# A two-layer decoder with routed experts: layer 0's rows are routed and sent in four groups, and its expert blocks are numbered as rows fill them

## The chip, the cores and the metric

The kernel runs on one core of a Trainium2 chip. The core has five engines with queues of their own: TensorE (PE, matrix products), VectorE (DVE), ScalarE (ACT), GpSimd (POOL) and SyncE (SP, here only for transfers). They meet through semaphores. The metric is the device time of one execution in microseconds; the median of three runs is taken.

## The reference, cut to what matters

Both layers run attention over the rows themselves, attention over a context, and a mixture of experts. There are 2048 rows of 256 numbers. The change is in the experts of layer 0: each row goes to the best 2 of 8 experts, each expert being two matrices (256 x 1024 and 1024 x 256) with a gelu between them.

```python
x_flat = x.reshape(B * T, C)                                 # the normed rows
router_probs = jax.nn.softmax(x_flat @ router_w.T, axis=-1)
top_k_probs, top_k_idx = jax.lax.top_k(router_probs, TOP_K)  # TOP_K = 2
top_k_probs = top_k_probs / (top_k_probs.sum(axis=-1, keepdims=True) + 1e-08)
cw = (jax.nn.one_hot(top_k_idx, E) * top_k_probs[..., None]).sum(axis=1)
for e in range(E):                                           # E = 8
    h = new_gelu(x_flat @ w1[e].T + b1[e])
    output = output + cw[:, e:e + 1] * (h @ w2[e].T + b2[e])
```

## The kernel before, in words

The rows lie in SBUF as 16 tiles `xs` of 128 rows; four tiles are a group. The kernel is a chain of stages, each a block of instructions for every engine; at the end of a stage its semaphores are cleared and all engines meet, so no engine enters the next stage early. Layer 0 has four stages: `linear_attention`, `softmax_attention`, `route` and `gelu_blocks`. Layer 1 has attention, attention with a first part of its routing inside (`head_attention`), the rest of the routing (`dispatch`) and its blocks (`silu_blocks`).

`route` does layer 0's routing in one go. A loop over the four groups norms the rows (statistics on VectorE, the inverse deviation on POOL, `norm_apply` on VectorE), turns them on TensorE, copies the turned rows and the rows themselves on ScalarE, and computes logits on TensorE. VectorE takes the row maximum off. After the loop, VectorE works on all 16 tiles at once: softmax, the best two per row (`max`, `match_replace`), normalised weights `rw`, and the choice `sel`. Two matrix products on TensorE count, for each row, the chosen rows ahead of it. Then `plan_vector` (L1370 and on) adds the counts of the tiles in order, gives each expert as many blocks of 256 rows as it needs, expert after expert, and writes the place of each row's two copies (`place`, L1411). After that it writes the owner of each block and the shares `pw`. POOL, which waited for `place`, sends the rows to DRAM (`sent_rows`) with 32 scatters (L1530), one for each tile and choice. Beside the scatters runs the bias path: TensorE turns the weights of a group (L1664, `pt`), ScalarE copies them (`cwT`), TensorE multiplies them with the experts' second biases (L1670), and VectorE adds the result to `xs` (L1602), tile by tile, with two PSUM buffers. POOL's wait for all scatters ends the stage.

`gelu_blocks` works through 23 blocks of 256 rows: 20 are filled, and the number is fixed. SP loads a block's rows (L1736, L1739), TensorE turns them, and four units of 12 + 12 matmuls follow for each block. The first matrix of unit u + 2 is multiplied before the second of unit u. After the first product VectorE adds the bias (L1790). Each expert's weights are 8 pieces, kept as two bf16 halves. The pieces of experts 0 to 3 were loaded and split during `linear_attention`. The other 32 are loaded and split by POOL during the blocks (L1765, L1771, L1773), in the order of the experts. At the first unit of a block TensorE waits for all pieces up to those of the block's expert; the counter started at 2:

```python
if u % UB == 0:
    pe.wait_ge(M["s"]["w_lo"], e * 8 + 10)
```

Layer 1's routing already works in rounds, through helpers that take a group of rows, rank them by counting matmuls (`route_counts`), open blocks for the experts whose open block is full (`route_ends`), and write places (`route_keys`, `route_places`). In `dispatch` these run next to the scatters of earlier rounds (`route_send`, L2098).

Of the kernel before, what the change touches and what calls it, by code (L numbers as in the profile page):

```python
# [6 lines left out]
P = 128  # L7
# [50 lines left out]
def norm_buffers(sb, pre):  # L58
    return dict(st=sb(f"{pre}_st", [P, TG, 6]), mv=sb(f"{pre}_mv", [P, TG, 2]), ve=sb(f"{pre}_ve", [P, TG]),
                rs=sb(f"{pre}_rs", [P, TG]), xn=sb(f"{pre}_xn", [P, TG, C]), junk=sb(f"{pre}_junk", [P, 2]))  # L60
# [714 lines left out]
def head_attention(nc, K, xs, W, ctx_dram, R, M, w_dram):  # L775
# [9 lines left out]
    with ExitStack() as ctx:  # L785
# [32 lines left out]
        L = route_scratch(lambda n, s, d=F32: sb("route_" + n, s, d))  # L818
# [128 lines left out]
        def _(pool):  # L947
# [410 lines left out]
def plan_buffers(sb, pb, NE):  # L1358
    return dict(pre=sb("pre", [P, NT, NE]), cnt=sb("cnt", [P, NE]), more=sb("more", [P, NE, NT]), nb=sb("nb", [P, NE]),
                e0=sb("e0", [P, NE]), e1=sb("e1", [P, NE]), base=sb("base", [P, NE]), k1=sb("k1", [P, NT, NE]),  # L1360
                k2=sb("k2", [P, NT, NE]), key=sb("key", [P, NT, NE]), p8=sb("p8", [P, NT, 8]), eq=sb("eq", [P, NT, NE]),
                eq2=sb("eq2", [P, NT, NE]),
                past=sb("past", [1, 64, NE]), owner=sb("owner", [1, 64]),
                before=pb("before", [P, NT * NE]), per_tile=pb("per_tile", [P, NT * NE]))


def plan_vector(dve, S, L, K, M, NE):

    n = [0]

    def link(op):
        n[0] += 1
        op.then_inc(S["plan"], 1)
        dve.wait_ge(S["plan"], n[0])

    def over_tiles(ap):
        return ap.unsqueeze(1).to_broadcast([P, NT, NE])  # L1380

    per_tile = L["per_tile"][:].rearrange("p (t e) -> p t e", e=NE)
    dve.wait_ge(S["counted"], 1)
    link(dve.memset(L["pre"][:, 0, :], 0.0))
    for t in range(1, NT):
        link(dve.tensor_tensor(L["pre"][:, t, :], L["pre"][:, t - 1, :], per_tile[:, t - 1, :], ALU.add))
    link(dve.tensor_tensor(L["cnt"][:], L["pre"][:, NT - 1, :], per_tile[:, NT - 1, :], ALU.add))

    link(dve.tensor_tensor(L["more"][:], L["cnt"][:].unsqueeze(2).to_broadcast([P, NE, NT]),
                           K["steps"][:, 0:NT].unsqueeze(1).to_broadcast([P, NE, NT]), ALU.is_gt))  # L1390
    link(dve.tensor_reduce(L["nb"][:], L["more"][:], AX.X, ALU.add))
    src, dst = L["nb"], L["e0"]
    d = 1
    while d < NE:
        dve.tensor_copy(dst[:, 0:d], src[:, 0:d])
        link(dve.tensor_tensor(dst[:, d:], src[:, d:], src[:, 0:NE - d], ALU.add))
        src, dst = dst, (L["e1"] if dst is L["e0"] else L["e0"])
        d *= 2
    end = src
    link(dve.tensor_tensor(L["base"][:], end[:], L["nb"][:], ALU.subtract))  # L1400
    link(dve.tensor_scalar(dst[:], L["base"][:], float(BR), None, ALU.mult))
    base = dst
    link(dve.tensor_tensor(L["k1"][:], L["pre"][:], L["before"][:].rearrange("p (t e) -> p t e", e=NE), ALU.add))
    link(dve.tensor_tensor(L["k2"][:], L["k1"][:], over_tiles(base[:]), ALU.add))

    link(dve.scalar_tensor_tensor(out=L["k1"][:], in0=L["k2"][:], scalar=1.0, in1=M["sel"][:], op0=ALU.add, op1=ALU.mult))
    link(dve.tensor_scalar(L["key"][:], L["k1"][:], -1.0, None, ALU.add))
    for t in range(NT):
        op = dve.max(L["p8"][:, t, :], L["key"][:, t, :])
    link(op)  # L1410
    dve.tensor_copy(M["place"][:], L["p8"][:]).then_inc(S["placed"], 1)  # L1411

    nb = M["NB"]
    link(dve.tensor_tensor(L["past"][:, 0:nb, :], K["blocks"][0:1, 0:nb].unsqueeze(2).to_broadcast([1, nb, NE]),
                           end[0:1, :].unsqueeze(1).to_broadcast([1, nb, NE]), ALU.is_ge))
    link(dve.tensor_reduce(L["owner"][:, 0:nb], L["past"][:, 0:nb, :], AX.X, ALU.add))
    link(dve.tensor_scalar(M["owner"][:], L["owner"][:, 0:nb], float(NE - 1), None, ALU.min))

    for c in range(M["TOP"]):
        link(dve.tensor_tensor(L["eq"][:], L["key"][:], L["p8"][:, :, c:c + 1].to_broadcast([P, NT, NE]), ALU.is_equal))  # L1420
        link(dve.tensor_tensor(L["eq2"][:], L["eq"][:], M["rw"][:], ALU.mult))
        link(dve.tensor_reduce(M["pw"][:, :, c:c + 1], L["eq2"][:], AX.X, ALU.add))

# [38 lines left out]
def route(nc, K, xs, R, pre, NE, TOP, NR, M):  # L1465

    NS = 8 - TOP
    l0 = NE == NR
    with ExitStack() as ctx:
        def sb(n, s, d=F32):
            return ctx.enter_context(nc.sbuf_tensor(f"{pre}_{n}", s, d))

        def pb(n, s, d=F32):
            return ctx.enter_context(nc.psum_tensor(f"{pre}_{n}", s, d))

        def over_experts(ap):
            return ap.unsqueeze(2).to_broadcast([P, NT, NE])

        B = norm_buffers(sb, "n")
        rows = M["xn"] if l0 else sb("rows", [P, NT, C])
        xnT = sb("xnT", [P, KC, GT])
        nm = sb("nm", [P, TG])
        sh = sb("sh", [P, NT, NE])
        ex = sb("ex", [P, NT, NE])
        z = sb("z", [P, NT])  # L1490
        rz = sb("rz", [P, NT])
        pr = sb("pr", [P, NT, NE])
        cand = sb("cand", [P, NT, NE + NS])
        top8 = sb("top8", [P, NT, 8])
        pick = sb("pick", [P, NT, 8])
        mark = sb("mark", [P, NT, NE + NS])
        wt = sb("wt", [P, NT, NE])
        zs = sb("zs", [P, NT])
        ze = sb("ze", [P, NT])
        mx = [pb(f"mx{b}", [P, 512]) for b in range(2)]  # L1500
        lg = pb("lg", [P, TG, NE])
        if l0:
            plan = plan_buffers(sb, pb, NE)
            cwT = sb("cwT", [NE, TG, P])
            pt = pb("pt", [NE, TG, P])
            pbias = [pb(f"pbias{b}", [P, 512]) for b in range(2)]
        S = named_semaphores(ctx, nc, pre, NORM_SEMS + " consts full emptied logits maxed shifted exped chain weighed cw_turned"
                  " cwT bias added counted plan placed scattered")
        block = ctx.enter_context(nc.Block())

        def bodies(eng, body):

            with eng.Fori(0, NG - 1) as i:
                body(i, False)
            body(NG - 1, True)

        @block.gpsimd
        def _(pool):
# [3 lines left out]
            with pool.Fori(0, NG) as i:  # L1522
                norm_pool(pool, S, B, K, i)
# [13 lines left out]
        def _(dve):  # L1537
# [9 lines left out]
            def body(i, last):  # L1547
                if not last:
                    norm_stats(dve, S, B, xs, i + 1)
# [1116 lines left out]
```

## Time and profile before

| what | value |
| --- | --- |
| median of three runs (lowest, highest) | 1491.17 us (1490.27, 1492.56) |
| the profiled execution, its own time | 1491.76 us |
| its span in the profile | 1489.4 us |
| TensorE busy | 1068.3 us (72%) |
| VectorE, ScalarE, POOL busy | 859.6, 665.2, 706.2 us |
| mean granted clock of TensorE | 0.856 |
| layer 0's routing, from the last add before it to the first load of the blocks | 317.13 to 408.62 us |

Times in the profile count from the start of the span. The busy time of an engine says little here, since the stages have different limits. The waits say who waited for whom, and the timeline gives the instructions in order with the idle time ahead of each.

### The profile page before, as it was taken

What the parts mean: (1) busy time and instruction counts of PE and PEld (TensorE: products, weight loads), DVE (VectorE), ACT (ScalarE), POOL (GpSimd) and SP (SyncE); (2) the same over time, 40 slices, a digit from 0 to 9 for tenths busy, and PEclk for the clock granted to TensorE, in tenths of its full rate; (3) what the DMA queues carried; (4) which work ended last, traced back from release to release, by engine and by line L of the source; (5) the groups of instructions that cost most, each with busy time, mean ns of one, the idle gap of its engine ahead of it and who ended that gap; (6) DMA issues with size and microseconds to landing.
All of it is one profiled execution on the core that took longest, in us unless ns stands there. A gap on an engine that the chain in (4) does not pass through costs nothing. (4 is left out here: it accounts for less than half of the span.)

```text
span 1489.4 us, 28721 instructions
## 1 busy us (share of the span) xinstructions
PE 1068.3 (72%) x8703; PEld 818.1 (55%) x8704; DVE 859.6 (58%) x2011; ACT 665.2 (45%) x2339; POOL 706.2 (47%) x835
## 2 busy tenths in 40 slices
PE   3787688865299999992788962988774102999970
PEld 1554466653178888881566641666563101888750
DVE  1553567655156655542788753666866880556873
ACT  1221577741045454541566632765641331555540
POOL 2776355532678500003676542434366784006775
PEclk9898899975589999996999996999975555999985
DMA  8324233300244311103100005555423672668973
GB/s 284 88 71 134 69 123 127 128 1 24 89 131 139 106 42 56 42 29 105 29 29 18 11 15 99 94 92 99 72 102 95 197 245 87 184 190 250 268 218 101
DMA packets 129947, 159.43 MB, mean 107 GB/s; under 512 B 13840, under 2 KB 106318, under 8 KB 129856
## 3 DMA queue, kind: packets, MB, share of 16 engines
q1 hardware_dynamic: 115008, 119.68, 28.6%
q0 software_dynamic: 14848, 38.59, 8.3%
q8 instruction: 50, 0.82, 0.2%
q14 instruction: 41, 0.34, 0.1%
HBM read 88.72 MB, written 72.88 MB: 109 GB/s over the span
## 5 line engine op out<-in xcount | busy, mean ns | idle before, releaser
L2312 POOL DMA_INDIRECT se_got<-back,m_place x96 | 99.9, 1041 | 122.2 <-DMA back<-se_yr 93.8
L1174 ACT ACTIVATE ha_p<-ha_sc,ha_nm 128x128 f32<-128x128 f32 x256 | 91.7, 400 | 80.0 <-PE ha_tp L1292 48.0
L951 POOL TENSOR_TENSOR ha_p<-ha_p,ha_rz 128x512 f32<-128x512 f32 x64 | 65.8, 1050 | 117.9 <-DVE ha_rz L1000 117.9
L446 POOL DMA_INDIRECT sa_got<-back_rows,place x32 | 32.9, 1027 | 176.4 <-POOLq L33 167.6
L1790 DVE TENSOR_TENSOR gb_hb<-gb_ph,sp_b 128x512 f32<-128x512 f32 x92 | 63.6, 692 | 85.2 <-PE gb_ph L1874 83.3
L609 ACT ACTIVATE sa_p<-sa_sc,sa_nm 128x128 f32<-128x128 f32 x256 | 91.1, 392 | 35.0 <-DVE sa_nm L490 32.0
L609 ACT ACTIVATE xa_p<-xa_sc,xa_nm 128x128 f32<-128x128 f32 x256 | 91.2, 393 | 27.0 <-PE xa_tp L694 15.8
L1874 PE MATMUL gb_ph<-gb_xh,sp_wh 128*128 128x256 bf16 x368 | 101.0, 275 | 0.7 <-issue 0.7
L1874 PE MATMUL gb_ph<-gb_xl,sp_wh 128*128 128x256 bf16 x368 | 101.1, 275 | 0.0
L1874 PE MATMUL gb_ph<-gb_xh,sp_wl 128*128 128x256 bf16 x368 | 101.0, 274 | 0.0
L437 POOL TENSOR_TENSOR xa_p<-xa_p,xa_rz 128x512 f32<-128x512 f32 x64 | 65.1, 1044 | 66.8 <-DVE xa_rz L494 66.8
L1824 ACT ACTIVATE gb_hf<-gb_hb 128x512 f32<-128x512 f32 x92 | 57.8, 629 | 76.1 <-DVE gb_hb L1790 76.1
L2408 PE MATMUL se_px<-ident,se_xr 128*128 128x128 f32 x256 | 39.2, 278 | 72.4 <-DMA se_xr<-sent 72.4
L437 POOL TENSOR_TENSOR sa_p<-sa_p,sa_rz 128x512 f32<-128x512 f32 x64 | 67.1, 1070 | 50.3 <-DVE sa_rz L494 50.2
L1794 DVE TENSOR_TENSOR gb_hl<-gb_hf,gb_hh 128x512 bf16<-128x512 f32 x92 | 77.9, 847 | 0.6 <-ACT gb_hh L1826 0.6
L2378 ACT ACTIVATE se_yr<-se_py 128x512 f32<-128x512 f32 x64 | 38.2, 598 | 78.9 <-PE se_py L2437 78.9
L2418 PE MATMUL se_pg<-m_wh,se_xh 128*128 x256 | 70.8, 277 | 2.6 <-DVE se_xl L2320 0.7
L1888 PE MATMUL gb_py<-sp_wh,gb_hh 128*128 x368 | 70.3, 273 | 0.8 <-DVE gb_hl L1794 0.8
L2408 PEld LDWEIGHTS se_px<-ident,se_xr 128*128 128x128 f32 x256 | 30.8, 144 | 72.7 <-DMA se_xr<-sent 72.7
L2418 PE MATMUL se_pg<-m_wl,se_xh 128*128 x256 | 70.4, 275 | 0.0
L2418 PE MATMUL se_pg<-m_wh,se_xl 128*128 x256 | 70.4, 275 | 0.0
L1888 PE MATMUL gb_py<-sp_wl,gb_hh 128*128 x368 | 70.2, 273 | 0.0
(441 smaller groups left out, 3383.2 us busy)
## 6 DMA issues: line engine op xcount, KB each, us to landing
sent<-sp_zero SPq DMA_DIRECT2D x8, 2048.0 KB, 7.9
se_xr<-sent SPq DMA_DIRECT2D x64, 256.0 KB, 3.3
back<-se_yr SPq DMA_DIRECT2D x64, 256.0 KB, 3.4
m_stage<-in_L_ffn_w SPq DMA_DIRECT2D x32, 384.0 KB, 4.7
sp_stage<-in_L_ffn_w SPq DMA_DIRECT2D x32, 256.0 KB, 2.6
sp_stage<-in_L_ffn_w POOLq DMA_DIRECT2D x32, 256.0 KB, 3.0
sent_rows<-sp_zero SPq DMA_DIRECT2D x1, 5888.0 KB, 19.2
gb_xr<-sent_rows SPq DMA_DIRECT2D x23, 256.0 KB, 3.1
```

The costliest lines, as they stand in the source:

```text
L437: pool.tensor_tensor(p[:, b], p[:, b], rz[:, b, :].unsqueeze(2).to_broadcast([P, 4, P]), ALU.mult).then_inc(S["scaled"], 1)
L609: op = act.activation(p[:, b, j, :], sc[b][:, j, :], ACT.Exp, bias=nm[:, b, j:j + 1], accum_out=z[:, b, j:j + 1])
L951: pool.tensor_tensor(p[:, b], p[:, b], rz[:, b, :].unsqueeze(2).to_broadcast([P, 4, P]), ALU.mult).then_inc(S["scaled"], 1)
L1174: op = act.activation(p[:, b, j, :], sc[b][:, j, :], ACT.Exp, bias=nm[:, b, j:j + 1], accum_out=z[:, b, j:j + 1])
L1790: dve.tensor_tensor(hb[:, u % 2], ph[u % 4][:], b1, ALU.add).then_inc(S["biased"], 1)
L1794: dve.tensor_tensor(hl[:, u % 4], hf[:, u % 2], hh[:, u % 4], ALU.subtract).then_inc(S["lo"], 1)
L1824: act.activation(hf[:, u % 2], hb[:, u % 2], ACT.Gelu_apprx_tanh)
L1874: op = pe.matmul(ph[u % 4][:, j, :], W[w][:, bass.ds(e * 2, 1), at:at + P].rearrange("p a n -> p (a n)"), x[:, m % 4, kc, :], start=(n == ...
L1888: op = pe.matmul(py[m % 2][:, a * C:(a + 1) * C], h[:, u % 4, j, a * P:(a + 1) * P], W[w][:, bass.ds(e * 2 + 1, 1), at:at + C].rearrange(" ...
L2312: pool.indirect_dma_start(out=got[:, t, c, :], out_offset=None, in_=M["back"][0:2 * done[k] * P, :], in_offset=bass.IndirectOffsetOnAxis(a ...
L2408: op = pe.transpose(px[m % 2][:, c, a, :], xr[:, m % NX, a, c * P:(c + 1) * P], K["ident"][:])
L2418: op = pe.matmul(pg[m % 2][:, a, :], x[:, m % 2, kc, a, :], part(w, es[2 * m + a], kc * C), start=(n == 0), stop=(n == 3 * KC - 1))
```

## The change

`route`, `plan_buffers` and `plan_vector` go. The helpers of layer 1's routing take their sizes (experts, choices, rows of a block, rounds) from the dictionary `M`, and both layers use them; layer 1's own instructions stay what they were. A new stage `route_blocks` does layer 0's routing in four rounds, one for each group.

- VectorE takes the statistics of all four groups ahead of the first logits. Then it does, for each group: the row maximum, the norm of the next group, softmax, choice, normalised weights, ranks, blocks and places. There are no loops in the program's stage any more: it is written out.
- A round opens a block for an expert when its rows up to and with this group need one more. Block numbers go up from round to round, and within a round by expert. The owner of a block is computed at the end from the ends of the rounds, and turned by TensorE into a row.
- POOL sends a group's eight scatters when the group's places are written.
- The biases and shares of all groups come behind the last group's places and the owners. The weights of the first group are turned on TensorE after that.
- The rows' normed form stays in four buffers of its own, so ScalarE's copies of the rows fall away; it evacuates two turned tiles by one instruction.
- The start loses two constants (two iotas on POOL, two copies on VectorE). `gelu_blocks` is unchanged.

```diff
-            route(nc, K, xs, R0, "r0", NE0, TOP0, NE0, M0)
+            route_blocks(nc, K, xs, R0, M0)
 gelu_blocks(nc, K, M0, NE0, H0, NG * IN_LINEAR)
...
+def route_normed_weights(dve, M, L, g):
+    mine = tiles_of(M["rw"], g)
+    link(dve, M, dve.scalar_tensor_tensor(out=L["pr"][:], in0=L["mark"][:, :, 0:M["NE"]], scalar=-FAR, in1=L["cand"][:, :, 0:M["NE"]],
+                                          op0=ALU.is_equal, op1=ALU.mult))
+    link(dve, M, dve.tensor_reduce(L["zs"][:], L["pr"][:], AX.X, ALU.add))
+    link(dve, M, dve.tensor_scalar(L["zs2"][:], L["zs"][:], 1e-8, None, ALU.add))
+    link(dve, M, dve.reciprocal(L["zs"][:], L["zs2"][:]))
+    link(dve, M, dve.tensor_tensor(mine, L["pr"][:], L["zs"][:].unsqueeze(2).to_broadcast([P, TG, M["NE"]]), ALU.mult))
...
+def route_blocks(nc, K, xs, R, M):
...
+        @block.gpsimd
+        def _(pool):
+            pool.iota(block_i[:], pattern=[[0, 1]], base=0, channel_multiplier=BR).then_inc(S["iotas"], 1)
+            pool.wait_ge(K["s"]["consts"], K["n_consts"])
+            for g in range(NG):
+                norm_pool(pool, S, Bs[g], K, g)
+            for g in range(NG):
+                pool.wait_ge(S["placed"], g + 1)
+                route_send(pool, M, g, xn[g], picks_of(M, g))
+            for g in range(NG):
+                pool.wait_ge(M["scattered"][g], 16 * len(picks_of(M, g)))
+        @block.vector
+        def _(dve):
+            def biased(g):
+                for t in range(g * TG, g * TG + TG):
+                    dve.wait_ge(S["bias"], t + 1)
+                    dve.tensor_tensor(xs[:, t, :], xs[:, t, :], pbias[t % 2][:, 0:C], ALU.add).then_inc(S["added"], 1)
+            norm_stats(dve, S, Bs[0], xs, 0)
...
+            norm_apply(dve, S, Bs[0], xs, 0)
+            for g in range(1, NG):
+                norm_stats(dve, S, Bs[g], xs, g)
+            for g in range(NG):
+                dve.wait_ge(S["logits"], g + 1)
+                route_shift(dve, M, L, lg).then_inc(S["shifted"], 1)
+                if g + 1 < NG:
+                    norm_apply(dve, S, Bs[g + 1], xs, g + 1)
+                route_softmax(dve, M, L, R, g)
+                route_choose(dve, M, L)
+                route_normed_weights(dve, M, L, g)
+                dve.wait_ge(S["counted"], g + 1)
+                link(dve, M, route_ranks(dve, M, L, g, rank, tot[:]))
+                route_round(dve, M, L, g)
+            route_owners(dve, M, before, *owner_scratch)
+            dve.sem_inc(S["weighed"], 1)
+            for g in range(NG):
+                route_shares(dve, M, g, eq, eq2, sums, 1.0)
+                biased(g)
+            dve.wait_ge(S["own_turned"], 1)
+            dve.tensor_copy(M["owner"][:], small[0:1, 256:256 + NB])
...
+        @block.tensor
+        def _(pe):
...
+            turn(0)
+            for g in range(NG):
+                if g:
+                    pe.wait_ge(S["shifted"], g)
+                for half in range(2):
+                    pe.wait_ge(S["emptied"], 2 * g + half + 1)
+                    op = route_logits(pe, L, R, lg, (2 * half, 2 * half + 1))
+                op.then_inc(S["logits"], 1)
+                if g + 1 < NG:
+                    turn(g + 1)
+                pe.wait_ge(S["chosen"], g + 1)
+                if g:
+                    pe.wait_ge(S["placed"], g)
+                route_counts(pe, K, M, g, rank, tot[:]).then_inc(S["counted"], 1)
+            pe.wait_ge(S["weighed"], 1)
+            pe.wait_ge(S["shifted"], NG)
+            pe.wait_ge(S["own_ready"], 1)
+            pe.transpose(small[0:1, 256:256 + P], M["own"][:], K["ident"][:]).then_inc(S["own_turned"], 1)
+            for g in range(NG):
...
+                    op = pe.transpose(pt[:, t, :], M["rw"][:, g * TG + t, :], K["ident"][:])
```

## Rows read from the trace of the kernel before

**Rows 1.** Waits of POOL, 290 to 420 us: total, times, longest.

```profile
POOL sent_rows L1530 <- DVE place L1411: 24.4, 1, 24.4
```

**Rows 2.** Timeline of routing's start: start, us, engine, line, operation, [idle before].

```profile
316.71 0.42 DVE L521 TENSOR_TENSOR xs<-xs,xa_py 128x256 f32<-128x256 f32 x1 [3.39 <-PE xa_py L714]
318.21 0.14 DVE L1541 MEMSET r_cand<- 128x96 f32 x1 [1.08 <-PEq L33]
...
321.84 1.39 DVE L75 TENSOR_SCALAR r_n_xn<-xs,r_n_mv,r_n_rs 128x256 f32<-128x256 f32 x4 [1.41 <-POOL r_n_rs L88]
...
323.14 1.40 DVE L65 BATCH_NORM_STATS2 r_n_st<-xs 128x6 f32 x4
...
328.35 0.19 DVE L1562 TENSOR_REDUCE r_nm<-r_lg 128x4 f32<-128x32 f32 x1 [0.61 <-PE r_lg L1652]
```

**Rows 3.** Timeline of the places, the scatters and the next stage's first load.

```profile
361.35 0.23 DVE L1411 CAST place<-r_p 128x128 int32<-128x128 f32 x1
...
362.53 1.29 POOL L1530 DMA_INDIRECT sent_rows<-xn_rows,place  x1 [24.36 <-DVE place L1411]
...
402.56 0.97 POOL L1530 DMA_INDIRECT sent_rows<-xn_rows,place  x1 [0.30 <-issue]
408.62 1.91 SPq L1736 DMA_DIRECT2D gb_xr<-sent_rows  x4
```

**Rows 4.** Timeline of POOL's splitting: pieces 1, 24 and 32 of 32.

```profile
416.44 1.15 POOL L1773 TENSOR_TENSOR sp_wl<-sp_stage,sp_wh 128x512 bf16<-128x512 f32 x1
...
484.48 1.16 POOL L1773 TENSOR_TENSOR sp_wl<-sp_stage,sp_wh 128x512 bf16<-128x512 f32 x1
...
506.30 1.16 POOL L1773 TENSOR_TENSOR sp_wl<-sp_stage,sp_wh 128x512 bf16<-128x512 f32 x1
```

**Rows 5.** Timeline of the kernel's start, one of the constants' copies.

```profile
3.71 0.17 DVE L2578 CAST blocks<-blocks_i 1x40 f32<-1x40 int32 x1
```

**Rows 6.** Timeline of layer 1's routing: first and last of one chain.

```profile
1164.31 0.32 DVE L1966 TENSOR_REDUCE rt_nm<-rt_lg 128x4 f32<-128x160 f32 x1
...
1172.77 0.17 DVE L2044 SCALAR_TENSOR_TENSOR m_place<-m_p,rt_miss 128x16 int32<-128x16 f32 x1
```

**Rows 7.** Timeline of layer 1's scatters, first, longest and last of 28.

```profile
1150.68 1.04 POOL L2098 DMA_INDIRECT sent<-m_xn,m_place  x1 [0.20 <-issue]
...
1180.52 1.74 POOL L2098 DMA_INDIRECT sent<-m_xn,m_place  x1 [0.30 <-issue]
...
1185.36 1.08 POOL L2098 DMA_INDIRECT sent<-m_xn,m_place  x1 [0.30 <-issue]
```

**Rows 8.** Timeline of one group's biases: weights turned, last add, next group turned.

```profile
366.84 1.02 PE L1664 MATMUL r_pt<-ident,rw 128*8 128x128 f32 x4
...
372.27 1.01 PE L1664 MATMUL r_pt<-ident,rw 128*8 128x128 f32 x4
372.37 0.42 DVE L1602 TENSOR_TENSOR xs<-xs,r_pbias 128x256 f32<-128x256 f32 x1 [0.43 <-PE r_pbias L1670]
```

**Rows 9.** Windows: length, busy PE, PEld, DVE, ACT, POOL (instructions), granted clock, DMA, GB/s.

```profile
317.00:322.00 5.00, 0.00 (x0) 0.00 (x0) 2.31 (x13) 0.00 (x0) 1.22 (x2) 0.67 0.02 5
...
365.00:384.00 19.00, 16.15 (x40) 8.51 (x40) 6.03 (x15) 1.76 (x3) 14.43 (x16) 0.50 0.29 104
...
414.00:418.00 4.00, 3.45 (x18) 2.52 (x19) 1.58 (x3) 1.74 (x2) 1.88 (x3) 0.54 0.45 162
418.00:423.00 5.00, 4.48 (x42) 3.82 (x41) 4.13 (x6) 3.71 (x7) 4.54 (x6) 1.00 0.40 107
```

**Rows 10.** Timeline: bias adds of blocks 6 and 7; one unit's start and its add.

```profile
481.71 0.69 DVE L1790 TENSOR_TENSOR gb_hb<-gb_ph,sp_b 128x512 f32<-128x512 f32 x1 [0.95 <-PE gb_ph L1874]
...
492.63 0.69 DVE L1790 TENSOR_TENSOR gb_hb<-gb_ph,sp_b 128x512 f32<-128x512 f32 x1 [0.80 <-PE gb_ph L1874]
...
499.31 0.27 PE L1874 MATMUL gb_ph<-gb_xh,sp_wh 128*128 128x256 bf16 x1
...
500.93 0.69 DVE L1790 TENSOR_TENSOR gb_hb<-gb_ph,sp_b 128x512 f32<-128x512 f32 x1 [0.88 <-PE gb_ph L1874]
```

More of the change, by code:

```diff
@@ L1367, in plan_vector @@
[L1367 to L1422, printed above, removed]
@@ new lines, in route_logits, with route_counts @@
+def route_logits(pe, L, R, lg, tiles):
+    for t in tiles:
+        for kc in range(KC):
+            op = pe.matmul(lg[:, t, :], L["rxT"][:, kc, t * P:(t + 1) * P], R["w"][:, kc, :], start=(kc == 0), stop=(kc == KC - 1))
+    return op
+def route_counts(pe, K, M, k, rank, tot):
+    _, first, end = M["rounds"][k]
+    for t in range(first, end):
+        for b in range(first, t):
+            pe.matmul(rank[:, t, :], K["all1"][:], M["sel"][:, b, :], start=(b == first), stop=False)
+        pe.matmul(rank[:, t, :], K["earlier"][:], M["sel"][:, t, :], start=(t == first), stop=True)
+    for t in range(first, end):
+        op = pe.matmul(tot, K["all1"][:], M["sel"][:, t, :], start=(t == first), stop=(t == end - 1))
+    return op
@@ L1498, in route @@
-        zs = sb("zs", [P, NT])
-        ze = sb("ze", [P, NT])
-        mx = [pb(f"mx{b}", [P, 512]) for b in range(2)]
[L1501 to L1508, printed above, removed]
+            return ctx.enter_context(nc.psum_tensor("r0_" + n, s, d))
@@ new lines, in route_blocks @@
+        xn = [sb(f"rows{g}", [P, TG, C]) for g in range(NG)]
+        Bs = [norm_buffers(sb, f"n{g}", xn[g]) for g in range(NG)]
+        M.update(s0=M["s"], links=[0], rounds=[(g, 0, TG) for g in range(NG)], NR=NE, ROWS=BR, own=sb("own", [P, 1]), blocks=sb("blocks", [P, 1]),
+                 ones=sb("ones", [P, NE]), cnt=sb("cnt", [P, 2, NE]), cap=sb("cap", [P, 2, NE]), after=sb("after", [P, NE]),
+                 ends=sb("ends", [P, NG + 1, NE]), key=sb("key", [P, NT, NE]), p8=sb("p8", [P, NT, 8]),
+                 sel=sb("sel", [P, TG, NE], BF16), wt=M["rw"])
@@ new lines, in route_blocks @@
+        rank = pb("rank", [P, TG, NE])
+        tot = pb("tot", [P, NE])
+        pt = pb("pt", [NE, TG, P])
+        pbias = [pb(f"pbias{b}", [P, 512]) for b in range(2)]
+        S = named_semaphores(ctx, nc, "r0", NORM_SEMS + " iotas full emptied logits shifted exped chosen counted placed chain own_ready own_turned"
+                             " weighed cw_turned cwT bias added " + " ".join(f"scattered{g}" for g in range(NG)))
+        M["s"], M["scattered"] = S, [S[f"scattered{g}"] for g in range(NG)]
@@ new lines, in _ @@
+            dve.wait_ge(S["iotas"], 1)
+            dve.tensor_copy(M["blocks"][:], block_i[:])
+            dve.memset(M["ones"][:], 1.0)
+            for n in ("cnt", "cap", "after", "ends"):
+                dve.memset(M[n][:], 0.0)
+            route_padding(dve, M, L)
+            norm_apply(dve, S, Bs[0], xs, 0)
[12 more added lines that the diff above has]
+                route_round(dve, M, L, g)
@@ L1654, in _ @@
[L1654 to L1670 removed]
+                        pe.wait_ge(S["added"], t - 1)
@@ L1675, in gelu_blocks @@
+                    pe.matmul(pbias[t % 2][:, 0:C], cwT[:, t % TG, :], R["b2"][:], start=True, stop=True).then_inc(S["bias"], 1)
+        M["s"] = M["s0"]
 def gelu_blocks(nc, K, M, NE, H, piece):
@@ L2532, in decoder @@
         K["n_weights"] = len(loads)
-        K["n_consts"] = 10
-        with nc.sbuf_tensor("steps_i", [P, NT], mybir.dt.int32) as steps, \
-                nc.sbuf_tensor("blocks_i", [1, NT * TOP0 + NE0], mybir.dt.int32) as blocks, nc.Block() as block:
+        K["n_consts"] = 6
+        with nc.Block() as block:
             @block.sync
```

478 lines of the change are left out of this document (168 added, 310 removed).

## The prediction

> **What bounds the kernel now.** I read the waits first, then the order of time around layer 0's routing, then the stages on both sides of it. The waits show that POOL's first scatter waited 24.4 us for the places [rows 1]: no row leaves until all 2048 rows are placed. The timeline gives the stage's frame. The last instruction of the attention before it, an add into xs, ends at 317.13, and VectorE starts routing 1.08 us later [rows 2]. The places are written at 361.35, the first of 32 scatters starts at 362.53, the last ends at 403.53, and SP's first load of the expert stage comes at 408.62 [rows 3]. So the stage lasts 91.5 us (317.13 to 408.62), in two halves that follow each other: 44.5 us of routing and 41.0 us of scatters (1.28 us each), with 5.1 us of landing and barriers behind. The biases, 16 small outputs of TensorE added into xs, lie hidden under the scatters.
>
> The next stage, the 23 expert blocks, is bound by TensorE. But it starts with the weights of experts 0 to 3 only; POOL splits the other 32 pieces while the blocks run, the first ending at 417.59, the 24th at 485.64, the last at 507.46 [rows 4]. In the old order of blocks (by expert) nobody waits for that.
>
> **The change, part by part.**
>
> Start-up constants: two iotas and two copies of 0.17 us fall away [rows 5]. SP's loads rule the start, so I take 0 (0 to 0.3 us gained).
>
> First group. Norm stats lose 0.4 us of start (memsets and a wait stood ahead of them), so the first rows are normed from about 321.45 instead of 321.84 [rows 2]. Before the first logits are read, VectorE now does the statistics of the other three groups: 1.40 us in the row plus some 0.35 of aggregation (an estimate) each, 5.25 us, from 322.75 to 328.0. TensorE's logits end there too: before, 6.5 us passed from the first normed row to the read of the logits (321.84 to 328.35 [rows 2]), and 321.45 + 6.5 is 327.95. So the first shift comes at 328.05.
>
> A group's chain. The same helpers already run in layer 1, where the chain from the row maxima to the places took 8.63 us (1164.31 to 1172.94 [rows 6]). Off that come 0.4 us of waiting for the exponential (now covered), 0.24 for the counts, 0.36 for the correction that layer 0 lacks, and about 1.4 because rows are 8 wide, not 40 and 32 (the row maximum takes 0.19 us against 0.32 [rows 2, 6]; some 14 wide operations). On top come the next group's norm, 1.39 [rows 2], and four more instructions for the normalised weights, 0.2 each by the mean of that chain. That makes 8.63 - 2.4 + 1.4 + 0.8 = 8.4 us to the places, and 0.35 more to the next group. TensorE's turns, counts and logits I take as ready in this cycle, by about 1 us (an estimate: the next logits follow the counts while VectorE computes weights and places, some 5 us). Places are ready at 336.4, 345.2, 354.0 and, with no norm to do but a 0.4 us wait, at 361.7. Bounds for the cycle: 8.4 to 9.5 us.
>
> The scatters. They keep their price beside VectorE: in layer 1, 27 of them from 1150.68 to 1185.36 came 1.284 us apart next to the same routing code, the longest at 1.74 us [rows 7]. Eight take 10.3 us, more than a cycle, so POOL never starves after its first wait: first at 336.4 + 0.95 = 337.4, last ended at 337.4 + 41.0 = 378.4, next stage at 378.4 + 5.1 = 383.5.
>
> Biases and shares. This is what is late next. They move behind the last places. Owners take 1.0 us, the owner row's turn on TensorE about 0.4, so the first weights turn at about 363.4. Before, one group took 5.95 us from that turn to its last add (366.84 to 372.79) and the next began 5.43 after it [rows 8]; it is TensorE at the low clock (granted 0.50, 1.2 GHz, busy 16.15 of 19 us [rows 9]). The shares (four short instructions) fit into VectorE's waits there. So the last add ends at 363.4 + 3 x 5.43 + 5.95 = 385.6, 385.8 with the owners' copy, and the next stage starts 1.1 to 2.5 us later; I take 1.4, near the entry at 318.21, since no transfer is then under way: 387.2. I add 0.6 for single VectorE instructions held up by POOL: **387.8**, 4.3 us behind the scatters. The stage gains 408.62 - 387.8 = 20.8 us (bounds 18 and 24).
>
> The order of blocks. Here the gain is handed back. Blocks are now numbered as rows fill them. Counting the reference's own choices on its inputs, the first 512 rows give the experts 146, 112, 212, 190, 108, 138, 40 and 78 rows: each opens one block of 256. Blocks 0 to 7 thus belong to experts 0 to 7, and TensorE's wait at the first unit of a block (the pieces of that expert) now meets POOL's splitting. A bias add follows the start of its unit by 1.62 us (499.31 to 500.93), so block 6 is due at 481.71 - 1.62 = 480.1 and block 7 at 492.63 - 1.62 = 491.0 [rows 10]. Expert 6's pieces are complete 485.64, expert 7's at 507.46 [rows 4]; eight pieces take 21.8 us, so expert 5's come at about 463.8, ahead of its block at 469.2 (10.9 before block 6), and expert 4's earlier still. Both times run from the same start of stage, so they shift together. TensorE stops 5.5 us at block 6 and some 9 to 11 us at block 7; what counts is the end of the second stop, 507.5 - 491.0 = 16.5 us lost.
>
> The clock after the stops. TensorE's clock was granted 0.67 in the 5 us after the stage's entry, with no matmul in it, and 0.50 afterwards [rows 9]; at the start of the blocks it was 0.54 for 4 us and then 1.00 [rows 9]. After stop two the restart at 1.2 GHz costs half of 3 to 5.7 us: 1.5 to 2.9, I take 2.2; that after stop one lies inside stop two. Together the expert stage loses 18.7 us (bounds 16 and 20.5). Everything behind it is the same work.
>
> **Sum** against the profiled execution's 1491.76 us (span 1489.4, 2.4 around it; 0.6 above the median of 1491.17): 1491.76 - 20.8 + 18.7 = 1489.7; from the median, 1489.1. I forecast **1489.0 us**.
>
> **The rivals.**
>
> *Scatters slowed by VectorE.* If the scatters that run beside routing, some 19 of the 32 (337.4 to 361.7), each cost the longest seen, 1.74 in place of 0.97 [rows 7], POOL ends 14.6 us later; after 4.3 of slack that is 10.3 us more: 1499. It turns slower than before by a measurable amount once each costs over 0.5 us more. Against it: the mean of 1.284 us beside the same code. The Trainium skill, "SBUF — State Buffer", Who interferes with whom, speaks for it: VectorE's copies and tensor_scalar operations in a two-port mode hold a port pair by which GpSimd writes descriptors, and the second to issue blocks fully. By that rule the four norm instructions of each group could stop a send; the rows show next to none of it. Chance 0.08.
>
> *The blocks don't wait.* If blocks came by expert as before, or the split ran ahead, only the gain stays: 1491 - 20.8 = 1470. Against it stand the counts above and the wait in `first`. Chance 0.04.
>
> *A cheaper tail.* If TensorE were granted 2.4 GHz in the biases, a group would take about 3.6 us in place of 5.43 (matmuls halved, VectorE's 0.42 us adds then the bound), the scatters would end the stage at 383.5, and the time would be 1485. For it: TensorE is busy there. Against it: it was just as busy at 0.50 before. Chance 0.1.
>
> *The clock stays low.* If after the second stop one whole block (11 us) ran at 1.2 GHz, the loss grows by 9 us: 1498. Against it the recovery within 4 us at the stage's start. Chance 0.04.
>
> **How the numbers follow.** The forecast has 0.74. Its own bounds (gain 18 to 24, loss 16 to 20.5) give 1483 to 1494, and within it I hold 1485.5 to 1492.5 likely. About 0.2%, 3 us, is what a measurement of this kernel can tell from no change. Of the forecast's 0.74, 0.26 lies below 1488.2, 0.47 between, 0.01 above 1494.2. With the cheaper tail and the unstopped blocks faster has 0.40, same has 0.47, and with the slowed scatters and the low clock slower has 0.13. The range reaches to the cheaper tail: 1484.5 to 1494.
>
> **What would show it.** Right: scatters start near 337 and are unbroken; the last bias add ends near 385; SP's first load of the blocks comes near 388; two TensorE waits for POOL's pieces, of 5 and about 9 us, at blocks 6 and 7; the blocks last 18 us longer. Wrong: no wait on the split; scatters at over 1.4 us; a granted clock of 1.00 in the biases; a cycle over 10.3 us, with POOL waiting for places.

## The result, and the profile after

On the chip of the first comparison the kernel after takes 1484.53 us (median of 6, 1482.66 to 1484.82) where the kernel before takes 1490.19 (median of 6): a ratio of 0.9959, 95% interval 0.9947 to 0.9971. On two further chips the differences of the medians were 3.8 us (1490.81 to 1486.99, ratio 0.9971, 0.9951 to 0.9991) and 4.7 us (1490.08 to 1485.39, ratio 0.9959, 0.9944 to 0.9974). The forecast was 1489.0, a change of -2.1: the sign is right, the size is less than half of what the first chip showed.

The profiled execution of after took 1484.48 us, its span is 1482.1. Its timeline (start, us, engine, line, operation, idle time before), from the last add of the attention to the first load of the blocks, answers to [rows 2, 3, 8]:

```profile
314.58 0.42 DVE L521 TENSOR_TENSOR xs<-xs,xa_py 128x256 f32<-128x256 f32 x1 [3.64 <-PE xa_py L714]
...
325.87 0.16 DVE L1429 TENSOR_REDUCE r_nm<-r_small 128x4 f32<-128x32 f32 x1
...
334.04 0.19 DVE L1521 SCALAR_TENSOR_TENSOR place<-r_p,r_miss 128x32 int32<-128x32 f32 x1
...
335.19 1.25 POOL L1575 DMA_INDIRECT sent_rows<-r_rows,place  x1 [7.61 <-DVE place L1521]
...
342.99 0.19 DVE L1521 SCALAR_TENSOR_TENSOR place<-r_p,r_miss 128x32 int32<-128x32 f32 x1
...
359.74 0.19 DVE L1521 SCALAR_TENSOR_TENSOR place<-r_p,r_miss 128x32 int32<-128x32 f32 x1
...
361.59 1.06 PE L1720 MATMUL r_pt<-ident,rw 128*8 128x128 f32 x4
...
367.12 1.01 PE L1720 MATMUL r_pt<-ident,rw 128*8 128x128 f32 x4
...
375.13 0.97 POOL L1575 DMA_INDIRECT sent_rows<-r_rows,place  x1 [0.31 <-issue]
...
383.71 0.42 DVE L1637 TENSOR_TENSOR xs<-xs,r_pbias 128x256 f32<-128x256 f32 x1 [0.43 <-PE r_pbias L1726]
384.05 0.16 DVE L1666 CAST sp_owner<-r_small 1x23 int32<-1x23 f32 x1
385.38 1.91 SPq L1793 DMA_DIRECT2D gb_xr<-sent_rows  x4
```

From the last add's end (315.00) the stage lasts 70.4 us in place of 91.5: **21.1 us less**. The places of the first group come 19.0 us after the entry, the next ones 8.95 us later; the 32 scatters run unbroken from 335.19 to 376.10; the biases, a group every 5.5 us, end 8.0 us behind the last scatter, at 384.13, and hold the blocks back.

POOL waits 7.6 us for its first places where it waited 24.4 [rows 1]. The waits of after between 380 and 660 us (total, times, longest), TensorE's for POOL's pieces being new:

```profile
PE gb_ph L1931 <- POOL sp_wl L1830: 12.6, 2, 9.9
...
POOL sp_wh L1828 <- DMA sp_stage<-in_L_ffn_w: 7.8, 5, 3.4
```

The timeline of after shows the two stops, TensorE's first unit of blocks 6 and 7, POOL's last split between them, and VectorE's last operation of the stage; the first lines answer to [rows 4, 10]:

```profile
460.39 0.28 PE L1931 MATMUL gb_ph<-gb_xh,sp_wh 128*128 128x256 bf16 x1 [2.65 <-POOL sp_wl L1830]
...
481.59 1.15 POOL L1830 TENSOR_TENSOR sp_wl<-sp_stage,sp_wh 128x512 bf16<-128x512 f32 x1
...
483.08 0.39 PE L1931 MATMUL gb_ph<-gb_xh,sp_wh 128*128 128x256 bf16 x1 [9.93 <-POOL sp_wl L1830]
...
661.67 0.69 DVE L1851 TENSOR_TENSOR gb_hl<-gb_hf,gb_hh 128x512 bf16<-128x512 f32 x1 [0.62 <-ACT gb_hh L1883]
```

Counted from the first load (385.38), block 7 starts at 97.70 us; before, it was due at 491.0 - 408.62 = 82.4. So 15.3 us are lost there. To the start of VectorE's last operation of the stage, the blocks take 276.3 us; before, 258.8 (408.62 to 667.38): **17.5 us more**, 2.2 of them behind block 7's start. The windows of after (length, busy PE, PEld, DVE, ACT, POOL, granted clock, DMA share, GB/s) show the clock in the rounds, in the biases, and around the second stop (compare [rows 9]):

```profile
334.00:361.00 27.00, 12.39 (x90) 11.32 (x90) 23.51 (x151) 3.08 (x7) 19.80 (x20) 0.50 0.26 93
361.50:383.00 21.50, 18.80 (x48) 10.34 (x48) 8.97 (x30) 2.35 (x4) 11.25 (x12) 0.50 0.21 77
473.00:483.00 10.00, 0.15 (x2) 0.00 (x0) 0.69 (x1) 1.34 (x3) 7.96 (x10) 0.62 0.44 131
483.00:486.00 3.00, 2.92 (x14) 2.10 (x15) 0.04 (x1) 0.00 (x0) 0.00 (x0) 0.50 0.00 0
486.00:488.50 2.50, 2.50 (x14) 1.78 (x12) 1.25 (x2) 1.15 (x2) 0.00 (x0) 0.50 0.00 0
488.50:491.00 2.50, 2.50 (x23) 2.12 (x22) 0.80 (x2) 0.00 (x0) 0.00 (x0) 0.90 0.00 0
491.00:496.00 5.00, 5.00 (x48) 4.53 (x46) 2.60 (x5) 2.79 (x5) 0.00 (x0) 1.00 0.00 0
```

The two stages make -21.1 + 17.5 = -3.6 us; the spans differ by 7.3. The other 3.7 lie in code that the change doesn't touch: the attention ahead ended 2.1 us earlier, and the part behind the blocks was 1.6 shorter. Whether those belong to the change had to be found out too.

### The profile page after: what moved, and what is told of

It is laid out like the page before. It is cut to its first block and busy times, and to the rows that moved or that the text cites. A ratio compares the mean times of both kernels' runs of the same rounds, so it can differ in the third digit from the quotient of the medians.

```text
span 1482.1 us, 28783 instructions
## 1 busy us (share of the span) xinstructions
PE 1073.8 (72%) x8758; PEld 822.1 (55%) x8759; DVE 862.0 (58%) x2089; ACT 660.5 (45%) x2318; POOL 704.1 (48%) x834
## 5 line engine op out<-in xcount | busy, mean ns | idle before, releaser
L2196 POOL DMA_INDIRECT se_got<-back,m_place x96 | 98.8, 1029 | 122.9 <-DMA back<-se_yr 94.9
L1174 ACT ACTIVATE ha_p<-ha_sc,ha_nm 128x128 f32<-128x128 f32 x256 | 91.8, 402 | 77.5 <-PE ha_tp L1292 46.7
L1945 PE MATMUL gb_py<-sp_wh,gb_hl 128*128 x368 | 71.3, 276 | 0.0
L2302 PE MATMUL se_pg<-m_wl,se_xh 128*128 x256 | 70.4, 275 | 0.0
L2302 PE MATMUL se_pg<-m_wh,se_xl 128*128 x256 | 70.4, 275 | 0.0
```

The lines of the kernel that those rows point to most:

```text
L1174: op = act.activation(p[:, b, j, :], sc[b][:, j, :], ACT.Exp, bias=nm[:, b, j:j + 1], accum_out=z[:, b, j:j + 1])
L1945: op = pe.matmul(py[m % 2][:, a * C:(a + 1) * C], h[:, u % 4, j, a * P:(a + 1) * P], W[w][:, bass.ds(e * 2 + 1, 1), at:at + C].rearrange(" ...
L2196: pool.indirect_dma_start(out=got[:, t, c, :], out_offset=None, in_=M["back"][0:2 * done[k] * P, :], in_offset=bass.IndirectOffsetOnAxis(a ...
L2302: op = pe.matmul(pg[m % 2][:, a, :], x[:, m % 2, kc, a, :], part(w, es[2 * m + a], kc * C), start=(n == 0), stop=(n == 3 * KC - 1))
```

## The experiments

**Is the whole loss the late pieces?** First the demand taken away:

```diff
-            dve.tensor_copy(M["owner"][:], small[0:1, 256:256 + NB])
+            dve.tensor_scalar(M["owner"][:], small[0:1, 256:256 + NB], 3.0, None, ALU.min)
```

> The changed kernel with one edit: the owner of every block is capped at expert 3, so experts 4 to 7 are left out of the computation and no block asks for a piece that is split during the blocks. POOL still splits all 32 pieces. Theory 'late pieces' (TensorE's two stops for the pieces of experts 6 and 7 and the slow clock behind them are the whole of what the expert stage lost, 276.3 us against 258.8): the stage shrinks by 17.5 us, to about 259, and the kernel takes 1484.5 - 17.5 = 1467 us. Rival 'other loss' (the stage is longer because of something else, for instance the colder start of the blocks or the transfers beside it): 1478 us or more. On the unchanged attention in front of the routing: theory 'spread' says that its last add, at 317.13 in the trace of before and at 315.00 in that of after, ends anywhere between 314 and 318; rival 'systematic' says within 0.5 of 315.0, as in every version with the new start.

Measured: 1467.28 us (median of 4), no wait on a piece, and blocks of 258.2 us (385.30 to 643.45), where before had 258.8. All of the loss goes with the demand.

Then the order of blocks alone, in the kernel before:

```diff
     link(dve.tensor_scalar(M["owner"][:], L["owner"][:, 0:nb], float(NE - 1), None, ALU.min))
+    link(dve.tensor_copy(M["owner"][:, 0:8], K["blocks"][0:1, 0:8]))
```

> The kernel before with one edit: blocks 0 to 7 are given to experts 0 to 7, as in the changed kernel, in place of 0,0,0,0,1,1,2,2 (so the rows of these blocks meet the wrong weights). Routing and scatters stay as they were. Theory 'late pieces': the order of the blocks by itself costs what the changed kernel lost, 16.5 us at block 7 (piece 32 at 507.46, block 7 due at 491.0) and 2.2 to 2.9 behind it for the clock: 1490.2 + 19 = 1509 us, with TensorE waits of about 5 and 10 us on POOL's pieces. Rival 'other loss': under 1495 us. On the attention in front: theory 'spread' says its last add ends between 314 and 318; rival 'systematic' says within 0.5 of 317.1.

Measured: 1506.77 us against 1489.58 for before on that chip, ratio 1.0115 (1.0085 to 1.0146). The order by itself costs 17.2 us by the medians, where 19 were expected. The profiled execution, the fastest of four, shows only one stop; the timeline (first load, last split, block 7's start):

```profile
406.13 1.92 SPq L1737 DMA_DIRECT2D gb_xr<-sent_rows  x4
...
498.64 1.15 POOL L1774 TENSOR_TENSOR sp_wl<-sp_stage,sp_wh 128x512 bf16<-128x512 f32 x1
...
500.13 0.39 PE L1875 MATMUL gb_ph<-gb_xh,sp_wh 128*128 128x256 bf16 x1 [10.15 <-POOL sp_wl L1774]
```

Its blocks took 272.5 us, not 276.3, because POOL's last split ended 93.7 us after the first load, where it had been 98.8 in the first trace of before. The supply, that is the time at which POOL has the last piece ready, moves between executions. I had not reckoned with that; it is taken up below.

**Is the gain the overlap?**

```diff
+            pool.wait_ge(S["placed"], NG)
             for g in range(NG):
-                pool.wait_ge(S["placed"], g + 1)
                 route_send(pool, M, g, xn[g], picks_of(M, g))
```

> The changed kernel with one edit: POOL waits for the places of all four groups before its first scatter. Theory 'overlap' (the gain of the routing stage is the scatters running beside the routing): the first scatter moves from 335.2 to about 361.1 (places at 359.9, 1.2 us later), 32 of them at 1.28 us end at 402.1, and with 5.1 us of landing the blocks start at 407.2 in place of 385.4: 21.8 us later, 1506 us. Rival 'routing itself became shorter' (the gain would be there without the overlap): under 1495 us. The second rival, that VectorE's work slows the scatters beside it, says that the held scatters run faster than those beside routing: under 1.24 us apart in place of 1.28.

Measured: 1505.78 us. The timeline, first and last scatter and first load:

```profile
359.99 1.25 POOL L1575 DMA_INDIRECT sent_rows<-r_rows,place  x1 [32.78 <-DVE place L1521]
...
399.87 0.97 POOL L1575 DMA_INDIRECT sent_rows<-r_rows,place  x1 [0.30 <-issue]
406.38 1.91 SPq L1793 DMA_DIRECT2D gb_xr<-sent_rows  x4
```

The stage lasts 91.8 us (from 314.63), as long as before: without the overlap nothing is gained. The 31 steps take 39.88 us, 1.286 each; beside the routing they took 39.94 (335.19 to 375.13), 1.288 each. Without the first step, which took over 1.5 us in both, the 19 steps beside the routing took 1.281 us each, and the last 13 of the held ones, with VectorE idle, 1.277. VectorE slows none of these scatters. By the Trainium skill's rule ("SBUF — State Buffer", Who interferes with whom) VectorE's copies and tensor_scalar operations in a two-port mode could block a send; no run here shows it in layer 0. In layer 1 a send can take longer: the one of 1.74 us in [rows 7] started while VectorE took one SBUF tile off another (`m_wl`, L2160, 1179.59 to 1181.42 in the first trace of before), and all sends of 1.39 us and more there overlap VectorE's work on two SBUF tiles. Layer 0's routing has no such operation of that length. Here it is VectorE that is held up: from places to places the rounds took 8.95, 8.95 and 7.80 us beside the scatters and 8.71, 8.69 and 7.78 us with the scatters held, mostly by one small operation of a round (L1466), which took 0.35 and 0.34 us in the first two in place of 0.17.

**What ends the routing stage?** The biases left out:

```diff
                 route_shares(dve, M, g, eq, eq2, sums, 1.0)
-                biased(g)
```

> The changed kernel without the second biases of layer 0's experts (their weights' turn, ScalarE's copies, the small products and VectorE's adds into the rows are left out; shares and owners stay). Theory 'biases end the stage': now the scatters do, the last ending at 376.1 (from an entry at 315.0) and the blocks starting 5.1 us behind it, at 381.2 in place of 385.4: 4.2 us less, 1480.3 us. Rival 'scatters already end it' (their landing and the barriers set the start of the blocks): no change, 1484.5 us. With the biases gone TensorE has nothing to do ahead of the blocks; if that makes its clock start slower there, up to 2 us come back: 1482.

(ScalarE's copies and TensorE's turns and products for them went too.) Measured: 1478.35 us. In the timeline the last scatter and the first load:

```profile
374.47 0.97 POOL L1575 DMA_INDIRECT sent_rows<-r_rows,place  x1 [0.30 <-issue]
380.97 2.03 SPq L1776 DMA_DIRECT2D gb_xr<-sent_rows  x4
```

The stage lasts 66.6 us (from 314.37), 3.8 less; 4.2 were expected, as the landing and the barriers took 5.5 us behind the last scatter (375.44), not 5.1. The biases ended the stage, the scatters are next. The time fell by more, 6.2 us under the first median of after. But POOL's supply was early in this trace (last split 95.3 us after the first load), and without the biases layer 1 computes on other rows, so the time is not evidence for more than the stage.

**Are the 3.7 us elsewhere part of the change?** Both kernels again, unchanged, on another chip.

> The kernel before once more, for a second trace of it. So far the same attention ended its last add at 317.13 in the first trace of before and at 315.0, 314.9, 314.7, 314.6 and 314.4 in five others, one of which (blocks 0 to 7 given to experts 0 to 7) has the very code of before up to there. Theory 'the first trace was a slow one': the last add ends within 0.6 of 314.7 here, the span is 1487 us or less instead of 1489.4, and the median of the rounds is near 1489. Rival 'it belongs to the kernel before': 317 again, 1489.4. The routing stage lasts 91.5 us, the blocks 258.8 us by either.

Measured: 1490.16 us; the last add ends at 315.68, neither within 0.6 of 314.7 nor at 317.

> The changed kernel once more, on the same chip as the kernel before. Routing stage 70.4 us from the last add (315.0) to the first load of the blocks. Theory 'the second stop ends when POOL's last piece does': the last of 32 splits ends between 93.7 and 99.2 us after the start of the blocks, as in the six traces so far, block 7's first unit starts 0.3 us behind it instead of 82.4 us after the start, and 2.2 to 2.9 us are lost behind that at the slow clock: the blocks take 258.8 us plus 13.5 to 19.7. So the time is 4 to 8 us under that of before on this chip, with the middle at 1484. Rival 'the stop has a fixed length': 17.5 us again to within 0.3, whenever the last split ends.

Measured: 1486.99 us (12 executions, 1478.45 to 1493.27), 3.8 less than before where 4 to 8 were expected. Block 7 starts 0.3 us behind the last split, which ends 97.2 us after the first load, and the blocks lose 16.8 us: the stop ends with POOL's last piece and has no fixed length. The last add of the attention ends at 317.25, as late as in the first trace of before. So the entry, the end of that add, is no property of either kernel: 317.1, 315.7, 314.7 with the code of before, 315.0, 317.3, 316.2 in the three traces of after. The part behind the blocks, from the first load of the next stage (674.23 before, 668.53 after in the first traces), took 815.2 and 813.9 us before, 813.6, 814.9 and 813.6 after, and 811.8 to 816.4 in the three kernels with another order of blocks (below), whose code behind the blocks is the same. Both differences lie within this spread.

And a third time for the size:

> The changed kernel on one more chip, for the size of the change: 1490.19 to 1484.53 us at first (5.7 less), 1490.81 to 1486.99 on the chip of the second traces (3.8 less). By the traces the routing stage gains 21.1 us and the blocks lose 16.8 to 17.5, so theory 'these two stages are all' gives 3.6 to 4.3 less, with what the spread of POOL's last split (93.7 to 99.2 us after the start) adds to single runs. Rival 'the rest of the kernel became faster too' says 5.7 again or more.

Measured: 1485.39 us, 4.7 less than before on that chip, between the two theories. The twelve traces side by side (times from the first load of the blocks; order, order_rounds and order_one come below):

| trace | last split ends | TensorE's stops | blocks, to VectorE's last operation |
| --- | --- | --- | --- |
| before, before_again | 98.8, 93.9 | none | 258.8, 259.4 |
| owners_capped | 98.2 | none | 258.2 |
| order, order_rounds | 97.8, 98.1 | none | 258.0, 258.3 |
| before_spread | 93.7 | 10.2 | 272.5 |
| no_biases | 95.3 | 2.3, 9.8 | 274.2 |
| after_again | 97.2 | 2.9, 9.7 | 276.2 |
| after | 97.4 | 2.7, 9.9 | 276.3 |
| after_third | 99.0 | 5.3, 9.7 | 277.7 |
| scatters_held | 99.2 | 5.2, 10.3 | 277.3 |
| order_one | 95.7 | 2.3 | 261.2 |

In the six with a stop at block 7 the blocks last 178.1 to 179.0 us beyond the last split: POOL's last piece sets the end of the stage, and 5.5 us of difference in the supply are 5 us of time. Without demand the same spread costs nothing.

**Can the loss be had back?** The owners are looked up by block, so the blocks may be walked in another order than they were opened in:

```diff
-            dve.tensor_copy(M["owner"][:], small[0:1, 256:256 + NB])
+            for to, frm, n in ((0, 0, 6), (6, 8, 1), (7, 6, 1), (8, 9, 1), (9, 7, 1), (10, 10, NB - 10)):
+                dve.tensor_copy(M["owner"][:, to:to + n], small[0:1, 256 + frm:256 + frm + n])
...
+        order = [0, 1, 2, 3, 4, 5, 8, 6, 9, 7] + list(range(10, NB))
...
-                sp.dma_start(xr[:, m], tiles(M["sent"][bass.ds((i * BB + m) * BR, BR), :])).then_inc(rows[m], 16)
+                b = order[i * BB + m] * BR
+                sp.dma_start(xr[:, m], tiles(M["sent"][b:b + BR, :])).then_inc(rows[m], 16)
```

> The changed kernel with the blocks walked in another order: 0 to 5, 8, 6, 9, 7, 10 and on, so that expert 6 is asked for one block later and expert 7 two blocks later (block 8 belongs to expert 0, block 9 to expert 2). The row of owners is copied in that order by six small copies, and SyncE's loads and stores are written out with the block's own rows. Position 7 is due at 82.4 us after the start of the blocks where expert 6's pieces are complete at about 75, and position 9 at 104.2 where expert 7's are complete by 99.2 at the latest. Theory 'late pieces': no wait of TensorE on a piece is left, the blocks take 258.8 us, and the kernel 1484.5 - 17.5 + 0.5 for the copies = 1467.5 us, as with the owners capped. Rival 'another order brings its own waits' (rows stored and loaded out of order, code of SyncE that is no loop any more): 1475 us or more.

Measured: 1468.51 us, ratio to before 0.9853 (0.9837 to 0.9869); no stop, blocks of 258.0 us.

Half of that, to see what a shorter stop costs (the edit against the last version; the copies of the owners follow the order):

```diff
-        order = [0, 1, 2, 3, 4, 5, 8, 6, 9, 7] + list(range(10, NB))
+        order = [0, 1, 2, 3, 4, 5, 6, 8, 7] + list(range(9, NB))
```

> The changed kernel with only expert 7's first block moved, by one position: blocks walk 0 to 6, 8, 7, 9 and on. Expert 6 is still asked for at position 6, where TensorE stops 2 to 3 us; expert 7 at position 8, due 93.3 us after the start of the blocks in a run without stops. Theory 'the second stop ends when POOL's last piece does': the last split ends at 93.7 to 99.2, so the first unit of position 8 starts there plus 0.3, at 96 (moved by the first stop) to 99.5 in place of 93.3: 2.7 to 6.2 us lost, 4 in the middle, and about 1 us at the slow clock behind short stops. The blocks take 258.2 + 5 = 263 us (261.5 to 266) in place of 276.2 and the kernel about 1473 us. Rival 'the second stop is one price whatever its length' (10 us of stop and clock as soon as expert 7 is late at all): 270 us or more, 1480.

Measured: 1473.40 us. The profiled execution was the fastest of five (1468.61); POOL's last split ended at 95.7, in time for position 8 behind the first stop, and one stop is left:

```profile
460.81 0.28 PE L1936 MATMUL gb_ph<-gb_xh,sp_wh 128*128 128x256 bf16 x1 [2.32 <-POOL sp_wl L1835]
```

Its blocks took 261.2 us, 3.0 over a run without stops. So this trace shows no late piece of expert 7, and the rival is judged by the times alone: the median lies 16.7 us under before, where the last version had 22.3. The 5.6 us between them are near the 5 of the theory and far from the 12 of one fixed price; a trace with a short second stop is missing.

Last, the biases of a group moved into the next group's round, on top of the first order (TensorE turns the weights of group g - 1 behind the logits of g and multiplies behind the counts):

```diff
                 route_round(dve, M, L, g)
+                if g:
+                    biased(g - 1)
...
             for g in range(NG):
                 route_shares(dve, M, g, eq, eq2, sums, 1.0)
-                biased(g)
+            biased(NG - 1)
```

> The last version, and in addition the biases of a group go into the next group's round: weights turned after the logits, the four products after the counts, two adds of two tiles each behind the places; only the last group's come behind the owners. Theory 'biases end the stage, and the scatters are next': a round grows by about 1.6 us of adds, from 8.95 to 10.6 us, slightly over the 10.24 that eight scatters take, so the last scatter ends about 1.2 us later, at 377.3 for an entry at 315.0, and the blocks start 5.3 us behind, at 382.6 in place of 385.4: 2.8 us less, 1464.7 us. Rival 'TensorE bounds the rounds' (6.0 us of turns, logits and counts are followed by 4.2 us of biases at the slow clock, and the turns come late): rounds of 12 us or more, last scatter past 380, no gain or a loss against the last version.

Measured: 1465.14 us against 1490.81 for before, ratio 0.9832 (0.9818 to 0.9847): the fastest version, 3.4 us under the last. The timeline, places of the four groups, last scatter, first load:

```profile
336.39 0.19 DVE L1521 SCALAR_TENSOR_TENSOR place<-r_p,r_miss 128x32 int32<-128x32 f32 x1
...
345.55 0.19 DVE L1521 SCALAR_TENSOR_TENSOR place<-r_p,r_miss 128x32 int32<-128x32 f32 x1
...
357.16 0.19 DVE L1521 SCALAR_TENSOR_TENSOR place<-r_p,r_miss 128x32 int32<-128x32 f32 x1
...
367.85 0.19 DVE L1521 SCALAR_TENSOR_TENSOR place<-r_p,r_miss 128x32 int32<-128x32 f32 x1
...
377.76 0.97 POOL L1575 DMA_INDIRECT sent_rows<-r_rows,place  x1 [0.30 <-issue]
384.26 1.91 SPq L1813 DMA_DIRECT2D gb_xr<-sent_rows  x4
```

The rounds grow to 9.2, 11.6 and 10.7 us, but POOL hardly runs out of scatters: its longest idle time between two of them is 0.54 us, where 0.30 is usual. The stage lasts 67.0 us (from 317.26) instead of 70.7 in the last version.

## Why the prediction was wrong in size

- **Routing stage: 20.8 us forecast, 21.1 measured** (70.4 us in all three traces of after, 91.5 and 91.4 before). First scatter 20.2 us after the entry (forecast 20.3), last bias add 69.1 (68.5 to 68.7), first load 70.4 (70.7). A round took 8.95 us where 8.4 + 0.35 stood. With the scatters held it took 8.7, so the 0.6 allowed for VectorE held up by POOL measured 0.5, inside the rounds and not at the end. The biases came last, as forecast.
- **The step that failed: the expert stage's loss, 18.7 us forecast, 17.5, 16.8 and 18.6 measured** (after against before, after_again against before_again, after_third against the mean of both traces of before). Its term "the end of the second stop, 507.5 - 491.0 = 16.5 us" was mis-sized: it measured 15.3, 15.1 and 17.0 us. It took POOL's last piece from one execution as if it were fixed, with the reason that "both times run from the same start of stage, so they shift together". They don't: the last split ended anywhere from 93.7 to 99.2 us after the start, and the 98.8 of the first trace was the third latest of twelve. The mechanism, a stop that ends with POOL's last piece, was right. The stops themselves were 2.7 (forecast 5.5) and 9.9 us (9 to 11) in the first trace of after; the first one's size has no weight, as forecast, because the second ends by POOL.
- **The clock after the stops: 2.2 us forecast**, 2.2 by the stage's difference, 3.0 by the windows (half of 5.5 us at 0.50 and a tenth of 2.5 us at 0.90). VectorE's bias adds settle most of the 0.8 between the two. Counted from the first load, each comes 18.2 us later than before from the second add of block 7 on, which is 2.9 behind the 15.3. The adds at 506.18 and 510.19 before are then 4.01 us apart, and the same two after only 3.37, as TensorE idles 0.6 us less there. So the slow clock cost 2.9 us, and 0.6 came back for another reason.
- **The sum.** With the measured stages it is -3.5 us (21.1 gained, 17.6 lost on the mean of the traces) against -2.1. That is what is shown of the miss: 1.1 us from the loss, 0.3 from the gain. The medians on three chips say -5.7, -3.8 and -4.7. What they have beyond -3.5, 2.2 us on the first chip, lies outside the two stages: entry and tail, which the prediction took as equal ("the same work"), are 0.8 us shorter on the mean of the three traces of after than on that of the two of before. With their spread of 3 and 5 us that can be chance, and no run settles it.
- **The base.** The execution of before that I worked from had 1491.76 us, 1.6 above what turned out as the median of before (1490.19 on that chip), of which I took off 0.6.
- **The rivals.** Scatters slowed by VectorE: 1.288 us beside it, 1.286 held back. Blocks that don't wait: two waits. The cheaper tail would have given 1485, close to the measured time, yet its mechanism isn't there: the granted clock was 0.50 all through the biases. The low clock for a whole block: over after 5.5 us at 0.50 and 2.5 at 0.90. So a time near a rival's is no evidence for it; its row decides. The lower end of the range, 1484.5, was set by the cheaper tail alone; that the first median lies just inside it is luck.
- The chances held most of their weight on the forecast's mechanism, which is the one that the traces show. They put "faster" at 0.40 because a gain and a loss of about 20 us each left so little between them; all three medians lie below the 1488.2 at which it let "faster" begin.

## What to carry to other kernels

When a forecast is a small difference of two large terms, look at how each varies between executions before choosing a value: an engine off the critical path (POOL's splitting, 93.7 to 99.2 us) has a spread that costs nothing until a change makes someone wait for it. When work is renumbered in the order of its arrival, ask in which order its inputs arrive: here the order of opening was good for the scatters and bad for the weights, and walking the blocks in a third order kept the gain and lost the stops (1486.99 to 1468.51 us on one chip). And price a tail behind an overlap at once: with the biases spread over the rounds the scatters became the end, another 3.4 us.

## What the runs showed that was not expected

The same code of POOL takes different time in two executions. Groups of the splitting (line, operation, count, busy us and mean ns, idle time before and its releaser) in the first trace of before:

```profile
L1773 POOL TENSOR_TENSOR sp_wl<-sp_stage,sp_wh 128x512 bf16<-128x512 f32 x32 | 39.4, 1232 | 2.6
L1771 POOL CAST sp_wh<-sp_stage 128x512 bf16<-128x512 f32 x32 | 20.5, 639 | 8.4 <-DMA sp_stage<-in_L_ffn_w 8.2
```

and in the second one:

```profile
L1773 POOL TENSOR_TENSOR sp_wl<-sp_stage,sp_wh 128x512 bf16<-128x512 f32 x32 | 37.0, 1155 | 2.6
L1771 POOL CAST sp_wh<-sp_stage 128x512 bf16<-128x512 f32 x32 | 20.1, 630 | 6.3 <-DMA sp_stage<-in_L_ffn_w 6.3
```

2.8 us of busy time and 1.9 us of waits for loads make 4.7 of the 4.9 us between them. The means hide how POOL's operations differ. Of the 384 splits (L1773) of the twelve traces 325 took 1.15 or 1.16 us, and 59 took 1.48 to 1.72; the first trace of before has six of these, the second none. The timeline of the first shows a long one, which starts while VectorE takes one SBUF tile off another (`gb_hl`):

```profile
429.95 1.04 DVE L1794 TENSOR_TENSOR gb_hl<-gb_hf,gb_hh 128x512 bf16<-128x512 f32 x1
...
430.52 1.49 POOL L1773 TENSOR_TENSOR sp_wl<-sp_stage,sp_wh 128x512 bf16<-128x512 f32 x1
```

and that of the second a short one, which VectorE's operation finds already running:

```profile
439.22 1.15 POOL L1773 TENSOR_TENSOR sp_wl<-sp_stage,sp_wh 128x512 bf16<-128x512 f32 x1
...
439.90 1.02 DVE L1794 TENSOR_TENSOR gb_hl<-gb_hf,gb_hh 128x512 bf16<-128x512 f32 x1
```

All 59 long splits started while `gb_hl` was running (in some both began within 0.03 us), and none of the 325 short ones did, though 131 of these started beside VectorE's operations with one operand in PSUM (`gb_hb`, `gb_xl`). In turn `gb_hl`, mostly 0.68 us, took over 0.8 us in 142 of the 171 cases in which it started during a split, and up to 1.67. So the one that starts second is the longer one, and the supply depends on how the two engines' steps happen to meet. This is read from the rows; no run moved either operation.

Stops of one length had two outcomes for TensorE's clock. The windows around the 2.32 us stop of order_one (stop, then the matmuls behind it):

```profile
458.50:460.80 2.30, 0.00 (x0) 0.00 (x1) 0.11 (x1) 1.25 (x3) 1.92 (x4) 1.00 0.49 131
460.80:463.30 2.50, 2.50 (x23) 2.25 (x24) 0.87 (x2) 0.14 (x1) 2.28 (x3) 1.00 0.89 299
463.30:466.00 2.70, 2.70 (x27) 2.42 (x26) 1.37 (x3) 1.01 (x2) 2.33 (x3) 1.00 0.30 97
```

and around the 2.25 us stop of no_biases:

```profile
451.80:454.10 2.30, 0.05 (x2) 0.03 (x2) 0.15 (x1) 1.30 (x3) 1.92 (x4) 1.00 0.48 114
454.10:456.60 2.50, 2.50 (x17) 1.98 (x18) 0.62 (x2) 0.00 (x0) 2.25 (x3) 0.71 0.82 283
456.60:459.00 2.40, 2.40 (x15) 1.76 (x14) 0.67 (x2) 1.15 (x2) 1.99 (x3) 0.59 0.49 135
```

The first kept 1.00, the second fell to 0.71 and 0.59 once its matmuls ran again: a short stop may cost its own length or about 1.7 us more (the lost shares of 2.5 and 2.4 us). No run shows what decides between the two.
